# Where TensorE picks the rows of q in the edge loop of a graph network

### What does this kernel compute?

```python
x_norm = _layernorm(x, ln_g, ln_b)
q = x_norm @ Wq.T + bq
k = x_norm @ Wk.T + bk
v = x_norm @ Wv.T + bv
dk = silu(edge_attr @ Wdk.T + bdk)
dv = silu(edge_attr @ Wdv.T + bdv)
attn = sum(q[dst] * k[src] * dk, axis=1)
attn = silu(attn) * cosine_cutoff(edge_weight)
msg = v[src] * dv * attn[:, None]
agg = segment_sum(msg, dst)
out = agg @ Wo.T + bo
```

### What was edited?

The picks of q move ahead of the first attribute product.

`pick_q` is called in `make` ahead of the first of the four attribute products, where it was called between the second and the third. The operations and their number stay as they are.

```diff
                     pe.wait_ge(activated, i * U + n * G + G)
                     pe.sem_inc(tick, 1)
                     for k in halves(n):
-                        if k % G == G // 2:
+                        if k % G == 0:
                             pick_q(i, n, windows)
                         if k % 2 == 0:
                             pe.wait_ge(attr_in[k // 2], i * 32 + 32)
```

### Where does the old version spend its time?

One profiled execution on the slowest core, in us unless ns is written; L12 is line 12 of the kernel. 1 busy time (PEld: TensorE's weight loads), 2 busy tenths in 40 slices (PEclk: granted clock), 3 DMA queues, 4 the chain that ended last, 5 costly groups with the idle time before them and its releaser, 6 DMA issues. The chain is left out here.

```text
span 2701.4 us, 47242 instructions
## 1 busy us (share of the span) xinstructions
PE 2037.5 (75%) x8425; PEld 1121.9 (42%) x8426; DVE 1629.5 (60%) x5358; ACT 1165.6 (43%) x3173; POOL 554.5 (21%) x626
## 2 busy tenths in 40 slices
PE   4444666666697797599794958899899989965994
PEld 2231111111254454355452535555555555533553
DVE  3665888888501502600366858888888888856105
ACT  0503888888200100100131148777777777741000
POOL 0000000000000000100000146656656556521001
PEclk8555555555798898799897969989999999977997
DMA  0001000000355402300332346666666666666714
GB/s 24 13 0 52 0 0 0 0 0 0 93 176 162 128 24 88 123 27 26 109 97 70 107 130 182 181 171 177 180 185 180 172 175 184 175 195 198 229 62 152
DMA packets 228423, 286.93 MB, mean 106 GB/s; under 512 B 24049, under 2 KB 192333, under 8 KB 228390
## 3 DMA queue, kind: packets, MB, share of 16 engines
q1 hardware_dynamic: 187110, 148.25, 18.1%
q0 software_dynamic: 41280, 138.31, 17.3%
HBM read 225.44 MB, written 61.02 MB: 106 GB/s over the span
## 5 line engine op out<-in xcount | busy, mean ns | idle before, releaser
L1360 POOL DMA_INDIRECT edge_kv<-kv,edge_src_now x440 | 466.0, 1059 | 201.7 <-issue 105.8
L1381 PE MATMUL edge_ps_d<-edge_w,edge_attr 65*128 65x512 f32 x880 | 446.2, 631 | 81.0 <-DMA edge_attr<-attr_t 54.1
L718 PE MATMUL agg_sums<-first_adj,agg_parts 128*128 x2400 | 419.8, 338 | 65.7 <-DVE agg_parts L672 65.7
L571 PE MATMUL build_part<-build_col_hot,build_row_hot 128*128 128x200 f16 x816 | 277.4, 348 | 182.5 <-DVE build_col_hot L507 107.2
L718 PEld LDWEIGHTS agg_sums<-first_adj,agg_parts 128*128 128x128 f16 x2400 | 236.4, 99 | 250.2 <-issue 86.0
L548 DVE TENSOR_TENSOR first_adj<-first_adj,build_part 128x200 f32 x816 | 288.7, 354 | 1.2
L1496 DVE SCALAR_TENSOR_TENSOR edge_prod<-edge_ps_q,all_q_scale,edge_kv 128x256 f32<-128x256 f32 x440 | 203.5, 480 | 93.4 <-DMA edge_kv<-kv,edge_src_now 81.8
L1381 PEld LDWEIGHTS edge_ps_d<-edge_w,edge_attr 65*128 65x128 f32 x880 | 158.1, 198 | 231.7 <-issue 228.6
L256 ACT ACTIVATE build_distance<-all_iota,build_row_now 128x128 f16<-128x128 f16 x816 | 249.3, 387 | 3.3
L1434 ACT ACTIVATE edge_d_kv<-edge_ps_d 128x512 f32<-128x512 f32 x440 | 233.2, 600 | 39.9 <-PE edge_ps_d L1381 38.8
L571 PEld LDWEIGHTS build_part<-build_col_hot,build_row_hot 128*128 128x128 f16 x816 | 85.3, 105 | 374.5 <-DVE build_col_hot L507 371.2
(11 more groups left out here) (240 smaller groups left out, 2139.4 us busy)
## 6 DMA issues: line engine op xcount, KB each, us to landing
adj_copy<-first_adj SPq DMA_DIRECT2D x8, 2500.0 KB
second_adj<-adj_copy SPq DMA_DIRECT2D x6, 2500.0 KB, 10.0
edge_attr<-attr_t SPq DMA_DIRECT2D x440, 32.5 KB
edge_dst_all<-dst_place SPq DMA_DIRECT2D x110, 128.0 KB, 4.2
agg_t<-agg_staged SPq DMA_DIRECT2D x64, 200.0 KB, 1.9
agg_raw<-x SPq DMA_DIRECT2D x75, 128.0 KB, 2.2
gcn_agg<-agg_t SPq DMA_DIRECT2D x75, 128.0 KB, 2.7
edge_kv<-kv,edge_src_now POOLq DMA_INDIRECT x440, 4.4
```

Of the source, the lines that this page charges most:

```text
L571: nc.tensor.matmul(part[:, k % GROUP, 0:NODE_TILES * BUILD_W], rows.hot[:, k, :], col_hot[:, k % GROUP, :], start=True, stop=True).then_in ...
L718: last = nc.tensor.matmul(ps[:, par, h, 0:CHUNK], parts[:, s, part, h * P:(h + 1) * P], adj[:, s, bass.ds((j * 2 + par) * CHUNK, CHUNK)], ...
L1360: nc.gpsimd.indirect_dma_start(kv[:, k, :], None, io["kv"], bass.IndirectOffsetOnAxis(ap=src_now[:, k:k + 1], axis=0), bounds_check=NODES_ ...
L1381: nc.tensor.matmul(ps_d[:, k % G, :], attr[:, k, :], w[:, :], start=True, stop=True).then_inc(multiplied, 1)
```

### What were the times without the change?

| what | value |
|---|---|
| time, median of 3 | 2701.37 us (2700.08 to 2702.8) |
| the profiled execution, its own time | 2703.1 us |
| its span in the profile | 2701.4 us |
| mean granted TensorE clock | 0.818 of full speed |
| PE busy, share of the span | 2037.5 us, 75% |
| DVE busy, share of the span | 1629.5 us, 60% |
| wait before edge_prod (L1496, DVE) for gathered kv | 81.8 us |
| wait before edge_ps_d (L1381, PE) for attributes | 54.1 us |
| wait before edge_total (L1519, DVE) for edge_ps_m | 26.1 us |

### What was predicted before the run?

The prediction took a closed loop through TensorE and VectorE, 7.56 us per half turn against 7.40, to bound the edge loop; about 17 us plus some 25 us for clock and late gathers gave 2743 us, range 2705 to 2800.

### Did it help?

The kernel now needs 1.2% more time.

The changed kernel takes 2731.01 us (median of 4 runs, 2726.55 to 2733.14) against 2700.72 us of the kernel before beside it: 1.0116 times the time, 95% interval 1.009 to 1.0143, or 30 us slower. The profiled execution took 2729.88 us, its span is 2728.2 us, and its mean granted clock is 0.829 where it was 0.818. Run once more in another set, where the kernel before took 2686.84 us, it took 2723.61 us, 1.0147 times (1.0113 to 1.0181), or 37 us slower. Its one trace is from the first set (2703.1 us), and the traces of all runs are read against it.

What follows compares the result with a forecast made beforehand.

Steps and rivals of the forecast that it cites:

- sum of five rows of the old trace: Edge loop: edge_pick to picks 0.29 us, picks 1.05, four attribute products 3.58, scatter to first addition 1.17, to next edge_pick 1.47.
- The steady loss: Edge loop: 7.56 us against 7.40, so 0.16 us in each of 109 half turns, about 17 us.
- The added 25 us for the clock and late gathers: Edge loop: halved clock finds no slack for longer products, late gathers add their scatter; some 25 us, an estimate.
- The forecast loss of 42 us: Whole kernel: about 17 us of steady loss plus some 25 us for clock and gathers, giving 2743 us.
- The strongest other way: Edge loop: loops overlap more, gathers keep pace, half turns even out at 7.3 us, about 2692 us; faster by over 0.2%: 0.13.
- the attribute wait of 54.1 us: TensorE in the edge loop: its wait for attributes goes because loads have longer to land, but pays nothing.

### Why was the prediction right, and where its sum was off?

**The kernel became slower because a loop closed through two engines.** With the picks of q ahead of the attribute products, TensorE can start no product of the next half turn (four steps of up to 128 edges) until VectorE has made the one-hot columns (edge_pick); VectorE makes these behind two additions; the additions wait for the scatter; and the scatter stands behind all four attribute products on TensorE. Apart from the few longest, the half turns of the loop took 7.58 us on the mean, where they took 7.19 before. Moving only edge_pick ahead of the additions, with the picks left first, brought the time to 1.0007 times that of the kernel before, while the changed kernel beside it took 1.0147 times. Moving edge_pick further back instead, behind one more scoring product and addition, lengthened the half turn by 0.68 us, just what the two take. Together these show the cause: the way from the scatter through the additions to edge_pick.

**The loop's length was forecast well.** The prediction's sum of five rows of the old trace was 7.56 us; the changed kernel takes about 7.51 and 7.62 in turn. With one product ahead of the picks and three behind them the time was 1.0008 times that before: a loop shorter than the rest costs nothing.

**The steady loss was mis-sized.** The prediction compared 7.56 us with the mean of the old trace, 7.40, and got 17 us. That mean also held the first two half turns, in which the loop fills (about 20 us), and nine long ones, most of them with a fallen clock. The others take 7.19 us, so the steady loss is 0.39 us in 107 half turns, 42 us.

**The added 25 us for the clock and late gathers had the wrong sign.** The prediction said that a halved clock would find no slack in the loop. Each fall did cost more: 3.5 us above the other half turns, before 2.0. But two long half turns had a fallen clock where seven had it before, 7 us instead of 14; in a repeat of the changed kernel the granted clock was 1.00 in all 16 stretches of 50 us of the loop. Why it fell less often was not tested. Nor did late gathers pile up: VectorE's wait for them fell from 81.8 to 10.0 us, and the likely reason is that in a longer half turn they land while VectorE waits for the scatter anyway.

**That the sum came near the measured time was partly luck.** The forecast loss of 42 us is near the measured 30 because the two errors, too small a steady loss and an added term of the wrong sign, partly cancel. From the first pick to the last the loop grew by 36.2 us; the stages before and behind it took some 7 us less in that execution. In another set the kernel lost 37 us.

**The strongest other way did not happen.** It held that gathers would keep the pace. They do not, once the loop is longer than theirs. That the attribute wait of 54.1 us would bring nothing was right: it is gone, and the kernel is slower.

Busy shares would not have found this. The Trainium skill, "Perfetto Trace Analysis", in "Identifying the Most-Contended Engine", calls the engine with the highest occupancy the most contended, but judges TensorE's headroom by its weight loads and its share of peak arithmetic. Over 16 stretches of 50 us in the edge loop VectorE's mean busy time fell from 43.20 to 41.11 us and that of TensorE's weight loads from 25.78 to 24.54: the same work in a longer time. Both fall while the loop gets slower, and neither shows why. The Trainium skill says in the next section of that page, "Optimization Strategy", to find the gaps and the semaphore that each waits for; the trace agrees, for the two waits that grew, VectorE's for the scatter (26.1 to 142.0 us) and TensorE's for edge_pick (15.9 to 110.9 us), are the loop.

That edge_pick does not pass the waiting additions is told by the rows: it starts 0.33 us behind the start of the second addition (2027.28 and 2027.61 us), after VectorE sat idle 1.29 us ahead of the first. Put ahead of them in the program, it starts 1.12 us before the first addition (2026.88 and 2028.00 us), so it had no need of them. The Trainium skill says in "TensorE: Matmul & The Clock Gate", under "Architectural detail", that VectorE and ScalarE take their queue strictly in order; the rows agree for VectorE.

### What carries over to other kernels?

Before an operation is put first on one engine, follow what it waits for back through the other engines until you come to the same engine again, and add up the rows of that loop; compare the sum with a half turn at the full clock, not with a mean that also holds long half turns and the filling of the loop. If the loop is longer, break it on the other side: here the producer (edge_pick) moved ahead of the operations that wait removed the loss (1.0007 times the kernel before). Move only that producer: with a neighbour taken along (VectorE's fourth product with gathered rows) the time was 1.0101 times that of the kernel before: VectorE waited 80.4 us for gathers again, and a half turn took 7.36 us instead of 7.19.

### What did the runs show of the hardware?

The granted clock does not simply follow how busy TensorE is. The kernel before has it the busier of the two, 45.20 of 50 us on the mean, with waits of uneven length, and its clock fell in 11 of 16 stretches; the changed kernel, at 43.28 us and with an idle time of about 1 us ahead of the picks in every half turn, has it in 2. These two falls came right behind longer gaps, of 1.84 and 1.99 us, while VectorE waited for late gathers. The first:

```profile
1804.87 1.20 PE L1392 MATMUL edge_ps_q<-edges_q_parts,edge_pick 128*128 x8 [1.84 <-DVE edge_pick L1490]
...
1806.01 6.39 PE L1381 MATMUL edge_ps_d<-edge_w,edge_attr 65*128 65x512 f32 x8
```

The four products took 6.39 us instead of 3.67, and that half turn 11.18 us. Yet one such gap is not enough: in a repeat of the changed kernel gaps of 1.74 and 2.14 us stand at the same places, the products behind them take 3.67 us, and the clock stays full. With 1.6 to 1.8 us of idle time in most half turns, where edge_pick was made later, the clock fell in every fourth once the loop had settled. A small delay in a tight loop can so cost more than its length: 74 us of added waiting came with about 128 us of longer half turns. What decides when the clock falls stays open.
